# Output projections with the bias added by VectorE, sums inverted batch by batch, and two broadcast transfers a batch

**Profiler page.** How to read it: one execution, slowest core, us unless ns; L and a number is a source line. 1 busy time by engine, 2 the same in 40 slices (tenths; PEclk the granted TensorE clock), 3 DMA queues, 4 the chain that set the end, 5 groups by cost and what they waited for, 6 DMA issues and landing times. The chain is left out here.

```text
span 8397.4 us, 115627 instructions
## 1 busy us (share of the span) xinstructions
PE 6082.6 (72%) x31800; PEld 3588.5 (43%) x31800; DVE 5216.6 (62%) x12000; ACT 3980.0 (47%) x7572; POOL 1916.7 (23%) x5152
## 2 busy tenths in 40 slices
PE   6799967799889967996844445544554554679978
PEld 3366646466534433444521333333333333334445
DVE  4423258432467736772286888888888887367821
ACT  1021122212136603662202888888888887036622
POOL 0000000000000000000002777777777775000000
PEclk9899988899889958998976666776776666589989
DMA  0000000000143325442012000000000000254420
GB/s 26 28 1 0 0 4 0 28 0 0 54 104 70 61 64 127 72 70 56 9 50 68 13 18 12 18 18 12 18 13 18 18 13 5 56 135 70 71 57 20
DMA packets 219752, 310.92 MB, mean 37 GB/s; under 512 B 37283, under 2 KB 124966, under 8 KB 219110
## 3 DMA queue, kind: packets, MB, share of 16 engines
q1 hardware_dynamic: 219142, 304.50, 15.6%
HBM read 196.23 MB, written 106.95 MB: 36 GB/s over the span
## 5 line engine op out<-in xcount | busy, mean ns | idle before, releaser
L1863 ACT ACTIVATE attn_b_heads_signs<-attn_b_heads_scores,attn_b_heads_at_now 128x256 bf16<-128x256 f32 (+6 forms) x1792 | 1463.7, 817 | 191.9 <-POOLq L1977 134.0
L1797 PE MATMUL attn_b_heads_sc<-attn_b_heads_ks,attn_b_heads_qs 96*128 96x512 bf16 (+3 forms) x768 | 319.2, 498 | 1139.0 <-DVE attn_b_heads_scores L2017 1105.3
L1481 ACT ACTIVATE ffn_heads_pt<-ffn_heads_sct 128x1024 f32<-128x1024 f32 (+3 forms) x768 | 588.3, 810 | 354.4 <-PE ffn_heads_sct L1412 271.2
L1827 PE MATMUL attn_b_heads_ov<-attn_b_heads_pt,attn_b_heads_v 128*17 128x128 f32 x4608 | 633.9, 289 | 62.1 <-ACT attn_b_heads_pt L1884 61.6
L1534 DVE TENSOR_REDUCE ffn_heads_nmax<-ffn_heads_sc 128x1 f32<-128x512 f32 (+1 forms) x896 | 586.0, 688 | 148.1 <-PE ffn_heads_sc L1386 80.9
L1797 PEld LDWEIGHTS attn_b_heads_sc<-attn_b_heads_ks,attn_b_heads_qs 96*128 96x128 bf16 x768 | 59.6, 108 | 1274.7 <-DVE attn_b_heads_scores L2017 1228.1
L1383 PE MATMUL ffn_heads_sc<-ffn_heads_ks,ffn_heads_qs 96*128 96x512 bf16 (+3 forms) x1536 | 483.9, 344 | 72.8 <-DMA ffn_heads_v<-v_rows 57.6
L1827 PEld LDWEIGHTS attn_b_heads_ov<-attn_b_heads_pt,attn_b_heads_v 128*17 128x17 f32 x4608 | 433.1, 102 | 214.8 <-issue 78.4
L1884 ACT ACTIVATE attn_b_heads_pt<-attn_b_heads_tp 128x512 f32<-128x512 f32 (+3 forms) x768 | 356.8, 486 | 221.3 <-PE attn_b_heads_tp L1811 220.7
L516 PE MATMUL ffn_dn<-ffn_w2e,ffn_he 128*128 128x256 f32 x2048 | 461.5, 384 | 0.0
L1811 PE MATMUL attn_b_heads_tp<-ident,attn_b_heads_e 128*128 128x128 f32 x2304 | 414.0, 320 | 56.9 <-DVE attn_b_heads_e L2112 56.9
(11 more groups left out here) (368 smaller groups left out, 13134.3 us busy)
## 6 DMA issues: line engine op xcount, KB each, us to landing
qk<-ffn_qkv_part SPq DMA_DIRECT2D x96, 256.0 KB, 2.2
ffn_heads_qs<-qk SPq DMA_DIRECT2D x192, 128.0 KB, 4.3
ffn_heads_ks<-qk SPq DMA_DIRECT2D x192, 128.0 KB, 6.5
v_rows<-ffn_qkv_vt SPq DMA_DIRECT2D x8, 2048.0 KB, 8.0
ffn_heads_v<-v_rows SPq DMA_DIRECT2D x32, 512.0 KB, 8.6
qk<-attn_a_qkv_part SPq DMA_DIRECT2D x48, 256.0 KB, 2.2
attn_a_heads_qs<-qk SPq DMA_DIRECT2D x96, 128.0 KB, 4.2
attn_a_heads_ks<-qk SPq DMA_DIRECT2D x96, 128.0 KB, 6.4
```

The costliest lines, as they stand in the source:

```text
L1481: nc.scalar.activation(pt[:, j % PT, 2 * p:2 * p + 2, 0:nb * P], sct[:, p, :, 0:nb * P], ACT.Exp).then_inc(pt_full, 1)
L1797: last = nc.tensor.matmul(sc[:, n % 2, lo:hi], qs[:, s % 4, t * P:(t + 1) * P], ks[:, s % 4, lo:hi], start=True, stop=not has)
L1827: last = nc.tensor.matmul(ov[:, half, (t % 4) * P:(t % 4 + 1) * P], v[:, h // 2 % PAIRS, h % 2, kb * VW:kb * VW + VH], pt[:, j % 4, m * P: ...
L1863: last = nc.scalar.activation(signs[:, OFF[t] - P:OFF[t + 1] - P], scores[:, h % 4, OFF[t]:OFF[t + 1]], ACT.Sign, bias=at_now[:, h % 4, 0, ...
```

**Timings so far.**

| | us |
|---|---|
| median of 3 runs | 8399.66 |
| lowest and highest | 8395.7 and 8406.57 |
| the profiled execution's own time | 8399.28 |
| its span | 8397.4 |
| PE busy in the span | 6082.6 |
| VectorE busy in the span | 5216.6 |
| ScalarE busy in the span | 3980.0 |
| `project_out` for `attn_a`, first transfer to the end of the last sum | 2945.6 to 3068.3 |
| the same for `ffn3` | 3814.4 to 3878.8 |
| the same for `attn_b` | 7154.3 to 7277.1 |
| the same for `ffn4` | 8018.1 to 8080.9 |

**Computes.**

```python
attn = softmax(scores)                              # 16 heads, head size 16
out = einsum('bhij,bhjd->bhid', attn, v)
out = out.transpose(0, 2, 1, 3).reshape(B, S, H)
x = x + (out @ w_out + b_out)                       # attn_a, attn_b
x = x + out @ o_w.T                                 # the attention of the ffn layers: no bias
```

**Modification.** The one-row matmul is gone; VectorE adds the bias, loaded to all partitions, to `target` a batch at a time, ahead of the sums from PSUM. The sums are loaded, inverted and written back in four parts, one for each batch. The heads' output of batch 0 is loaded ahead of the inversion. The 16 broadcast transfers of a batch become two, of 8 heads each. `ot` and `inverse` get a buffer for each of the four batches, and `y` takes eight PSUM banks in place of four.

```diff
@@ -1576,75 +1576,91 @@
     out_dram, sum_dram = o_dram
     with Stage(core, name) as st:
         wout = st.sb("wout", [P, DC, D])
-        ot = st.sb("ot", [P, 2, DC, S])
-        inverse = st.sb("inverse", [P, 2, DC, S])
-        half_sums = st.sb("half_sums", [P, S // 2])
+        ot = st.sb("ot", [P, B, DC, S])
+        inverse = st.sb("inverse", [P, B, DC, S])
+        sums = st.sb("sums", [P, B, P])
         if out_bias is not None:
-            bo = st.sb("bo", [1, D])
-        y = st.ps("y", [P, 4, 512])
-        w_in = st.sem("w_in")
-        o_in = [st.sem("o_in0"), st.sem("o_in1")]
+            bias = st.sb("bias", [P, D])
+        y = st.ps("y", [P, 8, 512])
+        w_in, bias_in = st.sem("w_in"), st.sem("bias_in")
+        sums_in, sums_inverted = [st.sem(f"sums_in{b}") for b in range(B)], st.sem("sums_inverted")
+        inverse_out, ot_in = [[st.sem(f"{n}{b}") for b in range(B)] for n in ("inverse_out", "ot_in")]
         ot_full, y_full, y_used = st.sem("ot_full"), st.sem("y_full"), st.sem("y_used")
-        sums_in, inverse_full, inverse_out = st.sem("sums_in"), st.sem("inverse_full"), st.sem("inverse_out")
         block = st.block()
+
+        def heads_of(b):
+            return sum_dram[b * NH:(b + 1) * NH, :]
 
         @block.sync
         def _(sp):
-            by_half = sum_dram.rearrange("h (a t) -> (h a) t", a=2)
-            sp.dma_start(half_sums[:], by_half).then_inc(sums_in, 16)
+            for b in range(B):
+                sp.dma_start(sums[:, b, :], heads_of(b).rearrange("h (a t) -> (h a) t", t=P)).then_inc(sums_in[b], 16)
             sp.dma_start(wout[:], wout_dram.rearrange("(c p) n -> p c n", p=P)).then_inc(w_in, 16)
             if out_bias is not None:
-                sp.dma_start(bo[:], out_bias.rearrange("(a n) -> a n", a=1)).then_inc(w_in, 16)
-
-            sp.wait_ge(inverse_full, 1)
-            sp.dma_start(by_half, half_sums[:]).then_inc(inverse_out, 16)
-            sp.wait_ge(inverse_out, 16)
+                sp.dma_start(bias[:], out_bias.partition_broadcast(P)).then_inc(bias_in, 16)
+
+            def load_heads(b):
+                sp.dma_start(ot[:, b], out_dram[b * D:(b + 1) * D, :].rearrange("(c p) t -> p c t", p=P)).then_inc(ot_in[b], 16)
+
+            load_heads(0)
             for b in range(B):
-                if b >= 2:
-                    sp.wait_ge(y_full, (b - 1) * TB // 2)
-                sp.dma_start(ot[:, b % 2], out_dram[b * D:(b + 1) * D, :].rearrange("(c p) t -> p c t", p=P)
-                             ).then_inc(o_in[b % 2], 16)
+                sp.wait_ge(sums_inverted, b + 1)
+                sp.dma_start(heads_of(b).rearrange("h (a t) -> (h a) t", t=P), sums[:, b, :]).then_inc(inverse_out[b], 16)
+            for b in range(B):
+                if b > 0:
+                    load_heads(b)
+                sp.wait_ge(inverse_out[b], 16)
                 for c in range(DC):
-                    for h in range(HC):
-                        sp.dma_start(inverse[h * HD:(h + 1) * HD, b % 2, c, :],
-                                     sum_dram[b * NH + c * HC + h, :].partition_broadcast(HD)).then_inc(o_in[b % 2], 16)
+                    rows = sum_dram[b * NH + c * HC:b * NH + (c + 1) * HC, :]
+                    sp.dma_start(inverse[:, b, c, :],
+                                 rows.rearrange("h (o t) -> h o t", o=1).to_broadcast([HC, HD, S])).then_inc(ot_in[b], 16)
 
         @block.vector
         def _(dve):
             def normalise(b):
-                dve.wait_ge(o_in[b % 2], (b // 2 + 1) * 16 * (1 + NH))
+                dve.wait_ge(ot_in[b], 16 * (1 + DC))
                 for c in range(DC):
-                    nc.vector.tensor_tensor(ot[:, b % 2, c, :], ot[:, b % 2, c, :], inverse[:, b % 2, c, :], ALU.mult)
+                    nc.vector.tensor_tensor(ot[:, b, c, :], ot[:, b, c, :], inverse[:, b, c, :], ALU.mult)
                 dve.drain().then_inc(ot_full, 1)
 
-            dve.wait_ge(sums_in, 16)
-            nc.vector.reciprocal(half_sums[:], half_sums[:]).then_inc(inverse_full, 1)
+            def add_bias(b):
+                tv = target[:, b * TB:(b + 1) * TB, :]
+                nc.vector.tensor_tensor(tv, tv, bias[:].rearrange("p (a d) -> p a d", a=1).to_broadcast([P, TB, D]), ALU.add)
+
+            for b in range(B):
+                dve.wait_ge(sums_in[b], 16)
+                nc.vector.reciprocal(sums[:, b, :], sums[:, b, :]).then_inc(sums_inverted, 1)
+            if out_bias is not None:
+                dve.wait_ge(bias_in, 16)
+                add_bias(0)
+                add_bias(1)
+                dve.drain()
             normalise(0)
             for b in range(B):
                 if b + 1 < B:
                     normalise(b + 1)
+                if out_bias is not None and b + 2 < B:
+                    add_bias(b + 2)
                 for i in range(b * TB // 2, (b + 1) * TB // 2):
                     dve.wait_ge(y_full, i + 1)
                     tv = target[:, 2 * i:2 * i + 2, :]
-                    nc.vector.tensor_tensor(tv, y[:, i % 4, :].rearrange("p (t d) -> p t d", t=2), tv,
+                    nc.vector.tensor_tensor(tv, y[:, i % 8, :].rearrange("p (t d) -> p t d", t=2), tv,
                                             ALU.add).then_inc(y_used, 1)
 
         @block.tensor
         def _(pe):
-            pe.wait_ge(w_in, 16 * (1 + (out_bias is not None)))
+            pe.wait_ge(w_in, 16)
             for b in range(B):
                 pe.wait_ge(ot_full, b + 1)
                 for k in range(TB // 2):
                     i = b * TB // 2 + k
-                    if i >= 4:
-                        pe.wait_ge(y_used, i - 3)
+                    if i >= 8:
+                        pe.wait_ge(y_used, i - 7)
                     for t in range(2):
-                        dst = y[:, i % 4, t * D:(t + 1) * D]
                         for c in range(DC):
-                            last = nc.tensor.matmul(dst, ot[:, b % 2, c, (2 * k + t) * P:(2 * k + t + 1) * P], wout[:, c, :],
-                                                    start=(c == 0), stop=(c == DC - 1 and out_bias is None))
-                        if out_bias is not None:
-                            last = nc.tensor.matmul(dst, core.ones[:], bo[:], start=False, stop=True)
+                            last = nc.tensor.matmul(y[:, i % 8, t * D:(t + 1) * D],
+                                                    ot[:, b, c, (2 * k + t) * P:(2 * k + t + 1) * P], wout[:, c, :],
+                                                    start=(c == 0), stop=(c == DC - 1))
                     last.then_inc(y_full, 1)
```

**After the run.** Change in run time: -1.1%.

The kernel went from 8400.86 us (8395.7 to 8406.57, 4 runs) to 8305.19 us (8298.15 to 8309.66, 4 runs): the ratio is 0.9885, with a 95% interval of 0.9868 to 0.9902. It is faster by 96 us, where 168 us were forecast, and 8305 us lies above the range.

What follows compares the result with a forecast made beforehand. TensorE was taken to bound the bias output projections, transfers those without; after the change, transfers would bound all four at 51 us. Savings of 2 x 13 + 2 x 71 = 168 us from 8400 gave 8232 us, between 8205 and 8297.

Steps and rivals of the forecast that it cites:

- 168 us were forecast: Whole kernel: 2 x 13 us saved in stages without a bias plus 2 x 71 us in those with one.
- the bias stages were bound by TensorE, and its clock would rise: Bias output projections: TensorE busy 100.94 of 124.4 us; without one-row matmuls, 2.4 GHz level and 0.86 us a tile.
- a clock that stays low: Bias stages: 64 us of matmuls from about 17 us on, 82 us a stage, 8292 us; chance 0.2.
- the bias additions on VectorE fit: Output projections with a bias: additions of 2.4 us a batch fit in VectorE's idle time.
- 37 us of work: Output projections without a bias, kernel before: transfer engines' work, 0.58 x 64.6 us, taken to bound all four stages after.
- strongest danger: Broadcast transfers: wide ones take four times as long as narrow, adding 216 us, ending at 8448 us; thought unlikely, slower 0.02.
- 51 us a stage: Each of four output projections: 9 + (37 - 4.6) + 2.4 + 8 x 0.86 us, bounded by transfers.
- the first broadcast go 9 us: Start of each output projection: sums' round trip, queued behind batch 0's heads, lets the first inverses go at 9 us.
- 32.4 us: Each output projection: 37 us of transfer work less 4.6 us for batch 0's heads, moved during the inversion.
- 9.3 us: End of each output projection: 2.4 us to multiply the last batch plus 8 x 0.86 us of its matmuls.
- 123 - 51 at 71: Each output projection with a bias: about 123 us before, 51 us after, put down as 71 us saved.
- 13 were forecast: Each output projection without a bias: 64 us before, 51 us after, 13 us saved.

**Why the prediction was wrong.**

**What moved the time.** The main cause of the gain is the one-row bias matmul. While it stood between the others, TensorE's granted clock stayed at 0.50, the 1.2 GHz level, through the 100.94 us of matmuls of a bias stage. With the bias moved to VectorE and nothing else changed, that stage went from 123 to 65 us and the kernel from 8400 to 8287 us. The main cause of the miss is the two broadcast transfers a batch, which run on half of the transfer engines; they took 51 us of the gain back (8254 us with the sixteen narrow ones put back, against 8305).

**Right: the bias stages were bound by TensorE, and its clock would rise.** The prediction took the matmuls of a bias stage to become like those of a stage without a bias. They did: 34.21 us busy at a mean clock of 0.71. So 8305 us came out near the 8292 us forecast for a clock that stays low, but not by that way. That it is the single row, and not the number of matmuls, was shown by a kernel that kept the bias matmul but spread it over 128 rows: 43.98 us for the same 192 instructions, and 8303 us.

**Right: the bias additions on VectorE fit.** They take 2.29 us a batch (2.4 were forecast), and with the narrow broadcast transfers the stages with a bias take 57 to 58 us, beside 54 and 55 for those without.

**Wrong: the transfers' work carried over unchanged.** The sum took 37 us of work on all 16 engines from the kernel before, though the change rewrites the transfers that make up half of it. The prediction named slow wide transfers as its strongest danger, but put it aside because both forms read whole 4 KB rows; the length of a row was not what mattered, and only a fourfold cost was priced. In the kernel after, the transfer share is 0.48 to 0.49 in stretches with nothing but these transfers. With 4 heads a transfer it fell to 0.24 and the kernel took 8347 us; with 16 heads a transfer, as wide and with as many bytes, it was 1.01 and the kernel took 8251 us (on a chip on which the kernel before took 8407 us). With the narrow ones put back it was 1.02, and 8254 us. Put alone into the kernel before, the wide transfers made it slower, 8429 against 8400 us.

**Short: 51 us a stage, even on 16 engines.** With the narrow transfers a stage takes 54 to 58 us. The sum let the first broadcast go 9 us after the stage's start, had all transfers landed 32.4 us later, and gave the last batch 9.3 us. Measured were 10.8, 35.7 and 10.4 us in `attn_a`, and 8.0, 36.9 and 10.4 us in `ffn4`: the 32.4 us took the engines to be full from the first broadcast on, but their share was 0.51 in the first 10 us of it in `ffn4`. Issuing the 16 transfers of a batch takes 7.28 us, but does not by itself explain the length: with two transfers of 16 heads, issued in 1.2 to 2.3 us, a stage takes 54 to 57 us too. Four stages with 3 to 7 us more are 20 us (224 - 4 x 51), most of the other 22 us (8254 - 8232) of the miss. Two slips in the prediction's sums (9 + 4.6 + 2.4 put at about 17, and 123 - 51 at 71) move its times by 2 us each and change nothing.

**Right in kind: the sums in parts, the early loads and the buffers gain.** They are all that differs, beside the bias, between the kernel with narrow transfers (8254 us) and the one before with the bias alone moved (8287 us): 33 us, 8 a stage, where 13 were forecast. Which of them gains it is not shown.

Made one after the other, the steps are -113 us for the bias, -33 for the sums, loads and buffers, and +51 for the wide transfers: -95 us, and -96 measured for the change. With 16 heads a transfer and the inverses transferred once for both halves, the kernel takes 8236 us, and 8230 us with the sums written back ahead of the heads. That this is close to the 8232 us forecast does not confirm the forecast's sum, for a quarter of the bytes is left out (6.3 MB a stage in place of 8.4).

**What to carry to other kernels.**

Before transfers are merged, look at the outermost dimension of the merged one, here the 8 heads that it reads: merging 16 transfers into 2 saved issue time that was not the limit and left half of the engines without work. A transfer share near 0.5 or 0.25 while an engine waits for transfers is the sign, and a layout that puts 16 in front mended it here; it also let half of the broadcast bytes be left out. And a small matmul can cost more than its own time: where one of a single row stood among the full ones, all of them ran at the low clock.

**What the runs showed of the hardware.**

- A busy transfer engine moved more when fewer were busy: about 25 GB/s with 4 busy, 18 to 20 with 8, and 14 to 16 with 16 (the rate, divided by 16 times the share). So half of the engines cost less than half of the rate: 139 to 154 GB/s beside 232 to 264. The share does not tell the rate by itself: with loads of the heads and wide transfers mixed it was 1.00 at 180 GB/s (2964 to 2971 us in the kernel after), and why is not shown.
- SyncE needs about 0.6 us to issue a wide transfer, but held 8.21 us at the two of a batch where 8 engines carried them and 10.40 us at the four of a batch where 4 did. Where 16 did, it issued two in 1.2 to 2.3 us, though those were full too (share 1.01 to 1.03). The long issue came with the few engines; whether it cost time of its own is not shown.
- TensorE, 100.94 us busy in a window of 101.70, with two one-row instructions in every six, was granted the 1.2 GHz level throughout; with 128 rows in place of the one it was granted the 2.4 GHz level after the first 5 us.
